# Routing behind the gates, a normalized input transposed by DMA, statistics and normalization on exchanged engines

### What is the reference?

```python
xn = _layernorm(x)                                # over the 1024 features
# recurrence ("attn")
w, k = (xn @ Wp + bp) parts 0, 1;  u = xn @ Wu + bu
gate = sigmoid(w_t);  s = gate * (s * tanh(k_t) + u_t) + (1 - gate) * s   # scan over tokens
attn = ys @ Wo + bo
# slots ("ffn"): 64 slots, top 8
h = gelu(concat([xn, mean(slot_init)]) @ w1 + b1)              # 2048 -> 512
route_logits = (h @ w2 + b2) / (abs(tau) + 0.1)                # 512 -> 64
alpha = softmax over the top 8 of 64, else 0
si = (alpha.T @ xn) / alpha.sum(tokens)
S_new = GRU(si @ Wih.T, S @ Whh.T);  S_comm = attention among the 64 slots
slot_values = layernorm(S_new + S_comm) @ wvp + bvp
ffn = (alpha @ slot_values) @ wo + bo
out = x + attn + ffn
```

### What does the change do?

Before the first gate only phase 0 is normalized and transposed. The gates start, and routing follows them: the routing of phase p starts at chunk `ROUTE[p]` (10, 16, 22, ..., every 6 chunks, later every 8) and spreads over 7 chunks. The weights of the gates are loaded first, those of the hidden layer after them. From phase 2 on xn_f is written by four DMA transposes (SBUF to SBUF) of 128x1024 bf16 a phase, issued by SyncE; phases 0 and 1 keep TensorE's transposes. The statistics are `bn_stats`/`bn_aggr` on VectorE, the normalization is four ScalarE activations with scale and bias. b2 leaves the logits' matmuls (64 matmuls of one row) and is added by VectorE, which also reads the logits out of PSUM. xn_tm has three buffers instead of two, the weight buffer cw two instead of three, and the loads of the GRU weights wait for given transposes (`turns`). The diff, cut to the lines that are new and some of their surroundings (what they replace stands in the kernel above):

```diff
+ROUTE = [max(10 + 6 * p, 8 * (p - 2) + 2) for p in range(NPH)]
+NORM = {1: 3}
+NORM.update((q, max(11 + 6 * (q - 2), 8 * (q - 3) + 4)) for q in range(2, NPH))
+GH = (5, 7, 9)
...
+def turns(p):
+    return 64 * ((p - 2) // 3 + 1)
...
+            if p >= 1:
+                sy.wait_ge(sem["se_ln"], 4 * (p - 1) + 2 * h + 2)
             sy.dma_start(out=t.x_sl[:, h, :, :],
                          in_=t.i_x[p * TP + h * 256:p * TP + (h + 1) * 256, :]
                          .rearrange("(n p) d -> p n d", p=128)).then_inc(sem[f"ld_x{h}"], 16)
+    def transpose_xn(p):
+        sy.wait_ge(sem["se_ln"], 4 * p + 4)
+        if p >= 3:
+            sy.wait_ge(sem["pe_u"], (p - 2) * ND)
+            sy.wait_ge(sem["pe_h"], (p - 2) * 4)
+        for i in range(TPT):
+            sy.dma_start_transpose(out=t.xn_f[:, p % 3, :, i * 128:(i + 1) * 128],
+                                   in_=t.xn_tm[:, p % 3, i, :]).then_inc(sem[f"ld_xf{p % 3}"], 16)
     load_x(0)
     sy.dma_start(out=t.cpack, in_=t.i_cpack).then_inc(sem["ld_const"], 16)
+    sy.wait_ge(sem["ld_wp1"], 16)
+    load_x(1)
     sy.dma_start(out=t.bias_s, in_=t.i_sel).then_inc(sem["ld_rows"], 16)
     sy.dma_start(out=t.s0_h[0:64, :], in_=t.i_slot[:, 0:512]).then_inc(sem["ld_rows"], 16)
     sy.dma_start(out=t.s0_h[64:128, :], in_=t.i_slot[:, 512:1024]).then_inc(sem["ld_rows"], 16)
+    load_x(2)
+    for J in range(NPH * ND):
+        ph, j = divmod(J, ND)
+        for q in range(2, NPH):
+            if NORM[q] + 3 == J:
+                transpose_xn(q)
+                if q + 1 < NPH:
+                    load_x(q + 1)
+        if j == ND - 1 and ph < NSPILL:
             sy.wait_ge(sem["ve_ys"], ph * ND + ND)
             sy.dma_start(out=t.d_ys[ph], in_=t.ys[:, ph % 2, :, :]).then_inc(
                 sem[f"st_ys{ph % 2}"], 16)
...
+    gp.wait_ge(sem["ld_x0"], 16)
     for j in range(ND):
         if j >= 2:
             gp.wait_ge(sem[f"ld_wp{j - 2}"], 16)
         gp.dma_start(out=t.wp[:, j], in_=t.i_wp_pk[:, j * 3072:(j + 1) * 3072]).then_inc(
             sem[f"ld_wp{j}"], 16)
+    gp.wait_ge(sem["ld_wp6"], 16)
+    gp.dma_start(out=t.cw[:, 0], in_=t.i_w1s_pk.rearrange("p (k f) -> p k f", k=ND)).then_inc(
+        sem["ld_w1s"], 16)
+    gp.dma_start(out=t.w1t, in_=t.i_w1t_pk.rearrange("p (k f) -> p k f", k=ND)).then_inc(
+        sem["ld_w1t"], 16)
+    gp.dma_start(out=t.w2, in_=t.i_w2_pk.rearrange("p (k f) -> p k f", k=4)).then_inc(
+        sem["ld_w2"], 16)
...
+    gp.wait_ge(sem["ld_xf0"], turns(3))
+    pair(t.i_Whh_pk, 0)
     gp.wait_ge(sem["pe_gh"], 1)
+    gp.wait_ge(sem["ld_xf1"], turns(7))
+    pair(t.i_Whh_pk, 1)
+    gp.wait_ge(sem["pe_gh"], 2)
+    gp.wait_ge(sem["ld_xf0"], turns(9))
+    pair(t.i_Whh_pk, 2)
+    gp.wait_ge(sem["pe_gh"], 3)
+    gp.wait_ge(sem["ld_xf1"], turns(10))
+    pair(t.i_Wih_pk, 0)
+    gp.wait_ge(sem["pe_slot"], 14)
+    gp.wait_ge(sem["ld_xf2"], turns(14))
+    gp.dma_start(out=t.tw, in_=jt(t.i_Wih_pk, 4)).then_inc(sem["ld_tw"], 16)
...
+    def xn_landed(p):
+        if p < 2:
+            pe.wait_ge(sem["ve_xnf"], 4 * p + 4)
         else:
+            pe.wait_ge(sem[f"ld_xf{p % 3}"], turns(p))
...
             for kh in range(4):
+                mm = pe.matmul(X[0][:, i * 64:(i + 1) * 64], t.h_f[:, kh, i * 128:(i + 1) * 128],
+                               t.w2[:, kh, :], start=(kh == 0), stop=(kh == 3))
...
+        if j == 0 and c == 0:
+            xn_landed(ph)
...
+    pe.wait_ge(sem["ld_const"], 16)
+    for i in range(TPT):
+        xn_transposes(0, i)
+    slot_init_T()
     for ph in range(NPH):
         for j in range(ND):
             for c in range(3):
+                g, J = 3 * j + c, ph * ND + j
                 gate_group(ph, j, c)
+                if ph == 0 and g in (21, 22):
+                    xn_transposes(1, 2 * (g - 21))
+                    xn_transposes(1, 2 * (g - 21) + 1)
+                if ph == 1 and g == 2:
+                    slot_mean()
+                if c == 2 and J - 6 in ROUTE:
+                    slots(ROUTE.index(J - 6))
+                if c == 1 and J in ROUTE:
+                    hidden(ROUTE.index(J), 0)
+                elif c == 2 and J in ROUTE:
+                    hidden(ROUTE.index(J), 1)
+                elif c == 0 and J - 1 in ROUTE:
+                    hidden(ROUTE.index(J - 1), 2)
+                elif c == 0 and J - 2 in ROUTE:
+                    hidden(ROUTE.index(J - 2), 3)
+                elif c == 2 and J - 2 in ROUTE:
+                    logits(ROUTE.index(J - 2))
+                elif c == 0 and J - 4 in ROUTE and ROUTE.index(J - 4) in GH:
...
+    def stats(q, i):
+        ve.wait_ge(sem[f"ld_x{i // 2}"], 16 * (q + 1))
+        for c in range(2):
+            ve.bn_stats(t.bn[:, i, c, :], t.x_sl[:, i // 2, i % 2, c * 512:(c + 1) * 512])
+        ve.drain()
+        ve.bn_aggr(t.mv[:, i, :], t.bn[:, i, :, :].rearrange("p c s -> p (c s)"))
+    def moments(q, i0, i1):
         if q >= 1:
+            ve.wait_ge(sem["se_rs"], q + 1)
+        ve.drain()
+        ve.tensor_scalar(t.nm[:, i0:i1], t.mv[:, i0:i1, 0], -1.0, None, ALU.mult)
+        ve.tensor_scalar(t.vv[:, i0:i1], t.mv[:, i0:i1, 1], EPS, None, ALU.add).then_inc(
+            sem["ve_mom"], 1)
...
+        ve.wait_ge(sem["pe_l"], p + 1)
+        ve.scalar_tensor_tensor(t.l_sb, X[0][:, 0:TPT * 64].rearrange("p (i s) -> p i s", i=TPT),
+                                t.invc, t.b2_b[:, None, :].to_broadcast([128, TPT, 64]),
+                                ALU.mult, ALU.add).then_inc(sem["ve_l"], 1)
...
+            J = ph * ND + j
+            if J == 7:
+                xn_feature(1, 2)
+                xn_feature(1, 3)
             recurrence(ph, j)
+            if J == 0:
+                slot_mean()
+            if J == 6:
+                xn_feature(1, 0)
+                xn_feature(1, 1)
+            if J == 8:
+                hidden_bias()
+            if J - 2 in ROUTE:
+                top8(ROUTE.index(J - 2))
+            if J - 4 in ROUTE:
+                alpha(ROUTE.index(J - 4))
+                if ROUTE.index(J - 4) in GH:
+                    gh_copy(GH.index(ROUTE.index(J - 4)))
+            for q in range(1, NPH):
+                if NORM[q] == J:
+                    stats(q, 0)
+                    stats(q, 1)
+                elif NORM[q] + 1 == J:
+                    stats(q, 2)
+                    stats(q, 3)
+                    moments(q, 0, TPT)
...
+    def rstd(q, i0, i1):
+        se.wait_ge(sem["ve_mom"], q + 2 if q >= 1 else i1 // 2)
+        if q >= 1:
+            se.drain()
+        se.activation(t.lv[:, i0:i1], t.vv[:, i0:i1], AF.Ln)
         se.drain()
+        se.activation(t.sr[:, i0:i1], t.lv[:, i0:i1], AF.Exp, scale=-0.5)
         se.drain()
+        for i in range(i0, i1):
+            rs = se.activation(t.smrn[:, i:i + 1], t.nm[:, i:i + 1], AF.Identity,
+                               scale=t.sr[:, i:i + 1])
+        rs.then_inc(sem["se_rs"], 1)
+    def normalize(q, i0, i1):
+        if q >= 3:
+            se.wait_ge(sem["pe_slot"], q - 2)
         se.drain()
+        for i in range(i0, i1):
+            se.activation(t.xn_tm[:, q % 3, i, :], t.x_sl[:, i // 2, i % 2, :], AF.Identity,
+                          bias=t.smrn[:, i:i + 1], scale=t.sr[:, i:i + 1]).then_inc(
+                sem["se_ln"], 1)
...
+    for h in range(2):
+        rstd(0, 2 * h, 2 * h + 2)
+        normalize(0, 2 * h, 2 * h + 2)
     _load_tab(se, TAB_SIG)
+    se.wait_ge(sem["ld_const"], 16)
+    se.activation(t.invc, t.tau_b, AF.Abs).then_inc(sem["se_tau"], 1)
     for ph in range(NPH):
         for j in range(ND):
+            J = ph * ND + j
             gates(ph, j)
+            if J - 6 in ROUTE:
+                alpha_T(ROUTE.index(J - 6))
+            if J - 1 in ROUTE:
+                gelu(ROUTE.index(J - 1))
+            new_exps = J - 4 in ROUTE
+            new_rstd = [q for q in NORM if NORM[q] + 2 == J]
+            if new_exps or new_rstd:
                 _load_tab(se, TAB_LNEXP)
+                if new_exps:
+                    exps(ROUTE.index(J - 4))
+                for q in new_rstd:
+                    rstd(q, 0, TPT)
                 _load_tab(se, TAB_SIG)
+            for q in range(1, NPH):
+                if NORM[q] + 3 == J:
+                    normalize(q, 0, TPT)
```

More of the change, by code:

```diff
@@ L58 @@
     + [f"ld_wp{j}" for j in range(ND)]
-    + ["ld_x0", "ld_x1", "st_ys0", "st_ys1"]
-    + [f"ld_cw{i}" for i in range(3)] + ["ld_xw0", "ld_xw1", "ld_fw", "ld_wqk", "ld_wv",
+    + ["ld_x0", "ld_x1", "ld_xf0", "ld_xf1", "ld_xf2", "st_ys0", "st_ys1"]
+    + [f"ld_cw{i}" for i in range(2)] + ["ld_xw0", "ld_xw1", "ld_tw", "ld_fw", "ld_wqk", "ld_wv",
                                          "ld_wvp", "ld_wo2", "ld_Wo"]
@@ L121, in sync_program @@
     load_xo(0)
+    load_ys(4)
     sy.wait_ge(sem["pe_u"], NPH * ND)
@@ L169, in jt, with pair @@
         return ap.rearrange("p (jt k f) -> p jt k f", jt=6, k=ND)[:, i]
+    def pair(ap, i):
+        for f in range(2):
```

(207 more changed lines are left out.)

140 lines of the change are left out of this document (20 added, 120 removed).

### Where does the old version spend its time?

The page is one execution under the profiler, slowest core; times in us unless marked ns, Lnnn a source line. Parts: engine busy times, 40 slices in busy tenths (PEclk is TensorE's granted clock), DMA queues, the critical chain, the costliest instruction groups (busy, mean ns, idle before and its releaser), DMA issues.

```text
span 1220.4 us, 16734 instructions; the slowest of 8 cores (1216.9 to 1220.4 us)
## 1 busy us (share of the span) xinstructions
PE 1120.8 (92%) x5906; PEld 520.4 (43%) x6021; DVE 632.2 (52%) x1087; ACT 487.7 (40%) x807; POOL 20.9 (2%) x41
## 2 busy tenths in 40 slices
PE   0436999999999999999999999999999999999998
PEld 0213444444444444444444444444434444444443
DVE  0223474756657474765747476574655733333333
ACT  2436556373645546373655637363323300000000
POOL 1010000000000000000000000000000000000000
PEclk9958999999999999999999999999999999999999
DMA  9992130334124031803113030315679299999996
GB/s 187 186 188 78 38 104 1 104 50 124 38 68 118 22 104 23 185 1 104 57 48 105 1 104 1 104 43 81 114 121 195 66 336 331 327 327 319 327 330 256
DMA packets 37389, 162.20 MB, mean 133 GB/s; under 512 B 3223, under 2 KB 5691, under 8 KB 31419
## 3 DMA queue, kind: packets, MB, share of 16 engines
q1 hardware_dynamic: 21771, 96.93, 25.7%
q0 software_dynamic: 6320, 30.63, 15.7%
q10 hardware_dynamic: 9216, 33.56, 6.8%
HBM read 143.49 MB, written 48.23 MB: 157 GB/s over the span
## 4 chain that ended last, share of the span: by engine, by line
PE 64%; DVEq 10%; DVE 8%; ACT 5%; issue 5%; DMA 4%; ACTq 2%; SPq 0%
PE ps L297 30%; PE ps L518 18%; PE ps L275 9%; DVEq L628 5%; ACT sb_dump L827 3%; DMA sb_x_sl<-x 2%; DVE sb_xn_tm L585 2%; ACTq L826 2%; PE ps L260 2%; DVEq L622 2%; DMA sb_cols<-cpack 2%; PE ps L525 1%; DVE sb_a_sb L629 1%; DVEq L609 1%; DVEq L583 1%
## 5 line engine op out<-in xcount | busy, mean ns | idle before, releaser
L297 PE MATMUL ps<-sb_xn_f,sb_wp 128*128 128x512 bf16 x2991 | 678.9, 380 | 5.3 <-issue 1.6
L297 PEld LDWEIGHTS ps<-sb_xn_f,sb_wp 128*128 128x128 bf16 x3072 | 297.3, 98 | 350.0 <-issue 6.0
L623 DVE SCALAR_TENSOR_TENSOR sb_a_sb<-sb_g_sb,sb_s_sb 128x512 f32<-128x512 f32 x128 | 88.6, 692 | 249.0 <-ACT sb_s_sb L886 243.4
L883 ACT ACTIVATE sb_g_sb<-ps,sb_cols 128x512 f32<-128x512 f32 x128 | 87.5, 684 | 212.6 <-PE ps L297 212.2
L807 DVE TENSOR_TENSOR sb_xo<-ps,sb_xo 128x1024 f32<-128x1024 f32 x64 | 75.4, 1220 | 168.9 <-PE ps L525 168.9
L633 DVE TENSOR_TENSOR_SCAN sb_ys<-sb_a_sb,sb_ys,sb_b_sb 128x512 bf16<-128x512 f32 x120 | 154.0, 1284 | 8.9
L886 ACT ACTIVATE sb_s_sb<-ps,sb_cols 128x512 f32<-128x512 f32 x128 | 87.5, 684 | 114.1 <-PE ps L297 113.0
L518 PE MATMUL ps<-sb_Wo,sb_yo 128*128 128x512 bf16 x564 | 126.5, 379 | 0.8 <-issue 0.3
L275 PE MATMUL ps<-sb_xn_f,sb_w1t 128*128 128x512 bf16 x502 | 122.6, 387 | 3.2 <-DVE sb_xn_f L592 2.8
L626 DVE SCALAR_TENSOR_TENSOR sb_b_sb<-ps,sb_cols,sb_g_sb 128x512 f32<-128x512 f32 x128 | 95.7, 747 | 39.7 <-PE ps L297 39.6
L518 PE MATMUL ps<-sb_Wo,sb_ys 128*128 128x512 bf16 x436 | 98.1, 379 | 0.8 <-issue 0.3
(11 more groups left out here) (153 smaller groups left out, 388.9 us busy)
## 6 DMA issues: line engine op xcount, KB each, us to landing
sb_x_sl<-x SPq DMA_DIRECT2D x32, 1024.0 KB, 9.7
sb_xo<-x SPq DMA_DIRECT2D x32, 1024.0 KB, 36.8
out<-sb_xo ACTq DMA_DIRECT2D x64, 512.0 KB, 11.1
ys_out<-sb_ys SPq DMA_DIRECT2D x14, 1024.0 KB, 4.0
sb_yo<-ys_out SPq DMA_DIRECT2D x9, 1024.0 KB, 40.6
sb_wp<-wp_pk POOLq DMA_DIRECT2D x8, 768.0 KB, 12.6
sb_cw<-Whh_pk POOLq DMA_DIRECT2D x6, 1024.0 KB, 15.3
sb_ys<-ys_out SPq DMA_DIRECT2D x5, 1024.0 KB, 41.8
```

The lines of the kernel that those rows point to most:

```text
L297: mm = pe.matmul(W[w_bank(g)], t.wp[:, j].rearrange("p (c k m) -> p c k m", c=3, k=ND)[:, c, k], t.xn_f[:, ph % 3, k, :], start=(k == 0), ...
L623: ve.scalar_tensor_tensor(t.a_sb, t.g_sb[:, j % 2, :], -2.0, t.s2_sb[:, j % 2, :], ALU.mult, ALU.mult)
L883: se.activation(t.g_sb[:, j % 2, :], W[w_bank(g)], AF.Sigmoid, bias=t.bpw[:, j:j + 1]).then_inc(sem["se_g"], 1)
```

### What were the times without the change?

| | |
|---|---|
| time, 3 runs | median 1223.45 us (1222.39 to 1223.54) |
| profiled execution, its own time | 1222.6 us |
| its span on the slowest core | 1220.4 us (all cores 1216.9 to 1220.4) |
| busy: TensorE, VectorE, ScalarE | 1120.8, 632.2, 487.7 us |
| HBM read, written | 143.49, 48.23 MB |

### What happened to the run time?

Run time went down by 5.4%.

The changed kernel takes 1157.6 us where the old one takes 1223.4: ratio 0.946, 95% interval 0.9445 to 0.9476, so 66 us faster. (Two of its four runs lie 25 us higher, with a lower clock on some cores; they are left out of the ratio, and a median over all four, 1170.11 us, mixes the two kinds.) The forecast was 1118 us; 40 us of the forecast gain of 105 us are missing.

What follows compares the result with a forecast made beforehand. The prediction took TensorE to bound the kernel from 116 us on. It summed 1074 us busy, 24 us idle at the start, 22 us later idle and 6 us for the first DMA transpose, less 8 us for clock: 1118 us, range 1088 to 1165.

Steps and rivals of the forecast that it cites:

- less work on TensorE: On TensorE, 448 of 512 transposes (34 of 39.0 us) and 64 b2 matmuls (12.7 us) go; busy 1121 to about 1074 us.
- a start in which TensorE idles 24 us instead of 77: Gates start at about 25 us, phase 0 ends at about 70 us; TensorE works 46 us and idles 24, before 77.
- the later idle time: TensorE's idle time after the start, about 22 us, stays as it was.
- tight first DMA transpose: Phase 2 has two chunks for its first DMA transpose; 6 us added to the sum.
- the low clock of the old start: The old kernel's start ran at a low clock; 8 us taken off the sum.
- the loads of the gates' weights as the pace of phase 0: Phase 0's gates go at the pace of weight chunks: 10.5 MB with x, some 57 us at 185 GB/s.
- no bound there: VectorE and ScalarE swap work, were busy 515 and 428 of 834 us before, and are not expected to bound.
- The strongest way to slower: Four DMA transposes feed each of 14 phases; one behind the other at over 15 us each they set the pace: 1247 us.

### Why was the prediction right in its direction and mechanism, and 40 us too low?

The forecast was 1118 us, by a sum: less work on TensorE (transposes 34 us, b2 12.7 us), a start in which TensorE idles 24 us instead of 77, the later idle time unchanged at 22 us, 6 us for a tight first DMA transpose, 8 us off for the low clock of the old start; the range 1088 to 1165 us held the measured 1157.6. That is TensorE busy 1066 us (1074 less 8) and idle 52 (24, 22 and 6); on the changed kernel's page it is busy 1082.5 us and idle 73.8 of a span of 1156.3. The idle time at the start came out as forecast (23.3 us); the first transpose cost 12.2 us, and the later idle time was 38.3 us.

**The main cause of the gain is the earlier start of the gates, with TensorE's lost work second.** Up to 116 us TensorE was idle 76.9 us in the old kernel, as two phases were normalized and routed ahead of all but the first few gates; in the changed one the first gate starts at 26.0 us (25 forecast), phase 0 is through at 69 us (70 forecast), and up to 121 us it is idle 23 us. The forecast put the loads of the gates' weights as the pace of phase 0; they were not: from 26 to 69 us TensorE is busy 41.8 of 43 us. With the hidden layer's weights loaded first again, the kernel took 11.8 us more (its ratio's interval is some 5 us wide to either side), in line with a first gate 7.4 us later and three waits for weights of 7.0 us in all: a delay of the start is paid at the end. No run has the earlier start alone, so its worth is what the other terms leave. Of TensorE's work, the 64 matmuls of b2 were worth 12.5 us (the old kernel without them took 1211.0 us; forecast 12.7), and the 448 transposes 23.6 us, measured by putting as many transposes back into a kernel in which TensorE hardly waits; the forecast had 34. That step failed in size: the row's busy time was not the transposes' price.

**The step that failed: as VectorE and ScalarE "swap work and were busy 515 and 428 of 834 us before", the forecast expected "no bound there" and left the later idle time at 22 us.** It was read from sums, and sums do not show this: in the changed kernel too ScalarE is busy only 39% of the span, VectorE 56%. But ScalarE ran in program order, and routing begun every six chunks brought the routing's exponentials and another phase's normalization into the same chunk: a table load, 1.06 us of exponentials, a table load and 4.63 us of normalization between two gates, on top of a variance with a pair of table loads of its own one chunk earlier. TensorE, four PSUM banks ahead, waited nine times, 23.0 us in all. Behind four of these waits, of 3.39 to 3.74 us, the granted clock fell to 0.50 to 0.62 for the next matmuls, some 8 us more; behind the other five, one of them 3.39 us long, it stayed at 1.00. With the exponentials of phases 0 to 7 evaluated one chunk earlier, and nothing else moved, the kernel took 1125.2 us, 32.4 less: the wait fell to 2.2 us and the granted clock between 134 and 450 us rose from 0.97 to 1.00. Of the 32.4 us, 3.7 are phase 2's transposes, which came sooner by the same move. The table loads are 1283 ns each in the trace, 92 of them instead of 69 in the old kernel, and 76 with that move. The Trainium skill's page "ScalarE activation tables: per-element evaluation and per-set limits", section "What a function is on this engine", puts two functions of different sets one load of 1283 ns apart; the trace agrees.

**The tight first DMA transpose was named and sized too small.** The forecast gave it 6 us; TensorE waited 12.2 us in one piece and then started at half its clock (granted 0.50 from 134 to 138 us). With phase 2 normalized and transposed one chunk earlier the kernel took 1146.0 us, 11.6 less.

**The strongest way to slower did not come about.** It needed DMA transposes of 15 us each; the trace shows 1.3 us on the queue and 3.3 us to landing, four in 7.5 us. The Trainium skill's page "DMA: Bandwidth & Descriptors", section "Latency and other measured facts", gives 350 to 400 GB/s for a contiguous DMA transpose and 261 with a non-contiguous middle dimension. In the changed kernel's DMA view from 127.3 to 133.0 us phase 2's four transposes of 256 KB stand alone:

```profile
DMA packets 4188, 1.04 MB, mean 183 GB/s; under 512 B 4188, under 2 KB 4188, under 8 KB 4188
```

They run at 183 GB/s, all in packets under 512 B, below both figures; their destination is not contiguous (blocks of 128 elements, 512 apart), so the second is the nearer one, and the measurement decides.

With both moves (phase 2 normalized and transposed one chunk earlier, and the exponentials of phases 1 to 7 one chunk earlier) the kernel took 1117.6 us, the number forecast for the change without them. The agreement is partly luck: in that run TensorE is busy 1072.1 us and idle 43.3, where the forecast had 1066 and 52. The transposes were overrated by 10 us, and the start with its low clock and its waits gave about as much more than the sum had. Of the 105.8 us of that kernel, 12.5 are b2, 23.6 the transposes' work, and 69.7, by subtraction, the start and the waits that went; 53.6 of these are the idle time up to 121 us. TensorE's busy time fell by 48.7 us (from 1120.8), some 12 more than b2 and the transposes; the low clock of the old start (0.82 up to 116 us) is the likely reason, but no run shows it apart.

### What carries over to other kernels?

An engine that is busy 39% can still stop the busiest one: when a schedule is made denser, list for each chunk what an in-order engine does between two results that the bottleneck needs, table loads included, and compare that with the buffers ahead, not with the average. Put work that needs the same table into one place, and heavy work into chunks that have none of it. Price removed matmuls by what they cost when they are put in or taken out, not by their row: the row was nearly half too high for the transposes (34.6 us for 23.6) and right for the one-row matmuls (12.7 for 12.5). Price a wait of the bottleneck by its length, and look at the granted clock behind it: four of the nine waits here cost more than half as much again.

### What did the runs show of the hardware that was not expected?

- A transpose of 128x128 bf16 in a full pipeline of matmuls adds 53 ns (23.6 us for 448, uncertain by some 3 us), though the profile shows 221 ns for each. The Trainium skill's page "TensorE: Matmul & The Clock Gate", section "Part 4: PE-mode transpose", has about 275 ns in a kernel's context; as a price of one more transpose this run does not bear that out, and the measurement decides.
- A matmul of one row and 64 columns cost 195 ns of kernel time (12.5 us for 64). The 128-row ones of 64 columns have 39 ns of busy time each in the run without them (10.1 us for 256), a fifth of that.
- After a wait of 3.74 us TensorE's next 16 matmuls of 128x512 took 6.7 us, where the 8 after them took 1.89: some 2.9 us lost to the clock beside the wait itself. Behind another wait, of 3.39 us, the next 16 took 3.78 us, at full clock.
